# Experts stage: inner values weighted by token ahead of the down product, split-precision passes over 384 columns, one PSUM sum over all experts

**Trace summary.** One profiled execution on the slowest core, in us unless ns is written; L12 is line 12 of the kernel. 1 busy time (PEld: TensorE's weight loads), 2 busy tenths in 40 slices (PEclk: granted clock), 3 DMA queues, 4 the chain that ended last, 5 costly groups with the idle time before them and its releaser, 6 DMA issues. The chain is left out here.

```text
span 3088.5 us, 53507 instructions
## 1 busy us (share of the span) xinstructions
PE 2707.1 (88%) x15644; PEld 2327.4 (75%) x15644; DVE 2215.3 (72%) x7011; ACT 1877.1 (61%) x4021; POOL 755.5 (24%) x984
## 2 busy tenths in 40 slices
PE   8789999999999998899999999988876765676766
PEld 6578888888888887899999999856644644455555
DVE  4366676676676673666666666693759998999997
ACT  1255655555555653554545444475678996899986
POOL 0033443443443343110101010005012231323221
PEclk9899999999999999899999999999987887788888
DMA  8423322322322321100000000000000000000000
GB/s 323 129 71 75 77 63 72 77 65 71 77 67 68 77 69 31 64 1 0 0 0 0 0 0 0 1 0 0 0 0 1 6 8 3 8 6 8 6 9 14
DMA packets 100387, 119.55 MB, mean 39 GB/s; under 512 B 18525, under 2 KB 93557, under 8 KB 100022
## 3 DMA queue, kind: packets, MB, share of 16 engines
q1 hardware_dynamic: 99846, 117.37, 13.8%
q10 hardware_dynamic: 432, 0.99, 0.1%
HBM read 38.07 MB, written 4.72 MB: 14 GB/s over the span
## 5 line engine op out<-in xcount | busy, mean ns | idle before, releaser
L1060 ACT ACTIVATE moe_gel<-banks,moe_up_b 128x384 f32<-128x384 f32 x384 | 220.4, 581 | 390.9 <-PE banks L971 390.6
L1132 DVE SCALAR_TENSOR_TENSOR moe_hid<-banks,moe_up_b,moe_gel 128x384 f32<-128x384 f32 x384 | 232.5, 616 | 180.5 <-ACT moe_gel L1060 170.4
L563 PE MATMUL banks<-att_u_hi,att_m_lo 128*128 128x288 f32 x1024 | 331.7, 324 | 4.3 <-DVE att_z L830 2.9
L564 PE MATMUL banks<-att_u_hi,att_m_hi 128*128 128x288 f32 x1024 | 302.3, 295 | 0.0
L565 PE MATMUL banks<-att_u_lo,att_m_hi 128*128 128x288 f32 x1024 | 301.2, 294 | 0.0
L981 PE MATMUL banks<-moe_w_down,moe_hid 128*128 128x128 f32 x2304 | 290.5, 276 | 1.2
L981 PEld LDWEIGHTS banks<-moe_w_down,moe_hid 128*128 128x128 f32 x2304 | 282.6, 192 | 5.7 <-issue 4.9
L969 PE MATMUL banks<-moe_x_hi,moe_w_lo 128*128 128x384 f32 x768 | 274.0, 357 | 5.2 <-DVE moe_hid L1132 1.9
L971 PE MATMUL banks<-moe_x_hi,moe_w_hi 128*128 128x384 f32 x768 | 259.4, 338 | 0.0
L970 PE MATMUL banks<-moe_x_lo,moe_w_hi 128*128 128x384 f32 x768 | 259.0, 337 | 0.0
L512 POOL TENSOR_TENSOR att_zs<-att_z 128x576 f32<-128x576 f32 x128 | 201.4, 1594 | 192.5 <-ACT att_z L728 128.9
(11 more groups left out here) (365 smaller groups left out, 7392.6 us busy)
## 6 DMA issues: line engine op xcount, KB each, us to landing
x<-in_x SPq DMA_DIRECT2D x32, 858.0 KB, 4.8
att_kk<-att_k_hi SPq DMA_DIRECT2D x256, 72.0 KB, 2.1
att_kk<-att_k_lo SPq DMA_DIRECT2D x256, 72.0 KB, 2.1
att_qq<-att_q_hi SPq DMA_DIRECT2D x256, 72.0 KB, 2.1
att_qq<-att_q_lo SPq DMA_DIRECT2D x256, 72.0 KB, 2.1
out_tokens<-pat_final SPq DMA_DIRECT2D x24, 192.0 KB, 2.0
fold_w<-in_att_w SPq DMA_DIRECT2D x1, 2048.0 KB, 17.7
moe_w_up<-in_moe_up SPq DMA_DIRECT2D x8, 256.0 KB, 6.4
```

Source lines behind the costliest of these rows:

```text
L563: mm(out, w["m_lo"][:, m], u_hi[:, of_head(h)], start=h == 0, stop=False)
L564: mm(out, w["m_hi"][:, m], u_hi[:, of_head(h)], start=False, stop=False)
L1060: f(gel[c][:, :], bank[2 * c][:, 0:CHUNK], ACT.Gelu_apprx_sigmoid, bias=up_b[:, 4 * e + c:4 * e + c + 1]).then_inc(s["gelu"], 1)
L1132: v.scalar_tensor_tensor(out=hid[e % 2][:, c * CHUNK:(c + 1) * CHUNK], in0=bank[2 * c + 1][:, 0:CHUNK], scalar=up_b1[:, m:m + 1], in1=gel[ ...
```

**Old kernel.**

- median of 3 runs: 3090.69 us
- profiled execution, its own time: 3090.37 us
- its span in the trace: 3088.5 us
- mean granted clock of TensorE: 0.936 of full
- TensorE busy: 2707.1 us (88%)
- VectorE busy: 2215.3 us (72%)
- ScalarE busy: 1877.1 us (61%)
- GpSimd busy: 755.5 us (24%)
- first to last hid of the experts: 1250.3 to 1992.1 us

**Computes.**

```python
logits = x @ router_w + router_b
top_w, sel = jax.lax.top_k(logits, 2)
top_w = jax.nn.softmax(top_w, axis=-1)
tok_w = zeros((T, E)).at[arange(T)[:, None], sel].add(top_w)
# for every expert e (all 8 are computed for all tokens):
gu = x @ Wgu + bgu                     # 128 -> 512
gate, up = split(gu, 2)
act = (up + 1.0) * quick_gelu(gate)    # 256 inner values
acc = acc + (act @ Wd + bd) * w_e[:, None]
# pattern layer
top_in_acts, top_in_idx = jax.lax.top_k(input_acts, 64)   # of 512, per token
```

**Change tried.** The weight of a token for an expert is spread over all 128 partitions by a product of a 0/1 matrix (`choose`) with the transposed weights w3T, in float32r, over 384 columns, into bank 5. VectorE multiplies the inner values by it. ScalarE and GpSimd split the weighted values into a rounded part g_hi and a rest g_lo, as x was split before. The down product has the weights as stationary operand, in three float32r passes over 384 columns, and all experts add up in one bank; acc, its additions and the products with the identity are gone. The down product of an expert comes two experts behind its up product, those of experts 6 and 7 in the next step. The router's weights are finished one step earlier, by a tanh in place of the exp and reciprocal. The weights come in 14 pieces through four staging tiles, 8 for up, 4 for down, 2 for choose, where they had tiles of their own. In the pattern layer the place of a threshold is computed from the sum of signs rounded to an even number.

```diff
+                for p, (kind, k) in enumerate(pieces):
+                    if p >= 4:
+                        was, n = pieces[p - 4]
+                        sp.wait_ge(split[was], n + 1)
+                    sp.dma_start(stage[p % 4][0:rows, :], dram["moe_" + kind][:, k * PIECE:(k + 1) * PIECE]
...
+                def rest(i, e, c):
+                    pool.wait_ge(s["g_hi"], n + 1)
+                    nc.gpsimd.tensor_tensor(g_lo[e % 2][:, half_], hid[e % 2][:, half_], g_hi[e % 4][:, half_].bitcast(F32),
+                                            ALU.subtract).then_inc(s["g_lo"], 1)
...
+                def by_weight(i, par, e):
+                    pe.wait_ge(s["w3T"], i + 1)
+                    at_least(pe, s["weighted"], 16 * i + 2 * e)
+                    mm(bank[5][:, 0:CHUNK], choose[:, e * P:(e + 1) * P], w3T[par][:, :], start=True, stop=True
+                       ).then_inc(s["by_w"], 1)
...
                 def down(i, e):
-                    pe.wait_ge(s["hid"], 16 * i + 2 * e + 2)
-                    at_least(pe, s["acc"], 8 * i + e - 1)
-                    for t in range(NT):
-                        for c in range(2):
-                            last = mm(bank[4 + e % 2][:, t * P:(t + 1) * P],
-                                      hid[e % 2][:, c * CHUNK + t * P:c * CHUNK + (t + 1) * P],
-                                      w_down[:, (2 * e + c) * D:(2 * e + c + 1) * D], start=c == 0, stop=c == 1)
+                    pe.wait_ge(s["g_lo"], 16 * i + 2 * e + 2)
+                    out = bank[4][:, 0:CHUNK]
+                    for c in range(2):
+                        mm(out, d_lo[:, w], g_hi[e % 4][:, half_], start=False, stop=False)
+                        mm(out, d_hi[:, w], g_lo[e % 2][:, half_], start=False, stop=False)
+                        last = mm(out, d_hi[:, w], g_hi[e % 4][:, half_], start=False, stop=e == E - 1 and c == 1)
                     last.then_inc(s["down"], 1)
-
-                def finish(m):
-                    mm(bank[7][:, 0:CHUNK], bias3[:, :], w3T[:, :], start=True, stop=False)
-                    for t in range(NT):
-                        last = mm(bank[7][:, t * P:(t + 1) * P], acc[:, t * P:(t + 1) * P], core.ident,
-                                  start=False, stop=t == NT - 1)
...
+                def high(i, e, c):
+                    act.wait_ge(s["weighted"], n + 1)
+                    nc.scalar.copy(g_hi[e % 4][:, half_], hid[e % 2][:, half_]).then_inc(s["g_hi"], 1)
...
-                            for e in range(E):
-                                act.wait_ge(s_up[e], 16)
-                                nc.scalar.copy(w_hi[:, piece], w_up[:, piece]).then_inc(s["w_hi"], 1)
+                            for p, (kind, k) in enumerate(pieces):
+                                if kind == "up":
+                                    act.wait_ge(s_piece[p], 16)
+                                    nc.scalar.copy(w_hi[:, piece], stage[p % 4][:, :]).then_inc(s["w_hi"], 1)
...
+                def weighted(i, e, c):
+                    dve.wait_ge(s["by_w"], 8 * i + e + 1)
+                    dve.wait_ge(s["hid"], n + 1)
+                    tt(rows, rows, bank[5][:, 0:CHUNK], ALU.mult).then_inc(s["weighted"], 1)
...
-                def add(i, e):
-                    for t in range(NT):
-                            last = v.scalar_tensor_tensor(out=acc[:, cut], in0=src, scalar=w, in1=acc[:, cut],
-                                                          op0=ALU.mult, op1=ALU.add)
...
-                    ranked = chain.mark(v.tensor_scalar(togo_[:, :], sign_sums[:, 2 * NT:3 * NT], -0.5,
-                                                        float(sel.k - sel.width // 2), ALU.mult, ALU.add))
+                    ranked = chain.mark(v.tensor_scalar(togo_[:, :], sign_sums[:, 2 * NT:3 * NT], 0.5, TO_EVEN,
+                                                        ALU.add, ALU.add))
```

More of the change, by code:

```diff
@@ L50 @@
 C_RAMP = C_LOW + 1
-C_COLS = C_RAMP + NPROC
+C_PLACES = C_RAMP + NPROC
+C_COLS = C_PLACES + PLACES
 def constants():
@@ L893, in experts @@
         sb = core.tiles("moe", mem)
-        w_up, w_down = sb("w_up", P, E * 4 * P), sb("w_down", P, E * 2 * D)
         router, router_b, up_b = sb("router", P, E), sb("router_b", P, E), sb("up_b", P, 4 * E)
         w_hi, w_lo = sb("w_hi", P, E * 4 * P, dt=F32R), sb("w_lo", P, E * 4 * P, dt=F32R)
+        d_hi, d_lo = sb("d_hi", P, E * 2 * D, dt=F32R), sb("d_lo", P, E * 2 * D, dt=F32R)
+        stage = [sb(f"stage{i}", P, PIECE) for i in range(4)]
+        choose = sb("choose", ROWS, E * P, dt=F32R)
         x_hi = [sb(f"x_hi{i}", P, CHUNK, dt=F32R) for i in range(2)]
@@ L914, in experts @@
         hid = [sb(f"hid{i}", P, 2 * CHUNK) for i in range(2)]
[L915 to L920, removed]
+        g_hi = [sb(f"g_hi{i}", P, 2 * CHUNK, dt=F32R) for i in range(4)]
+        g_lo = [sb(f"g_lo{i}", P, 2 * CHUNK, dt=F32R) for i in range(2)]
+        pieces = ([("up", 0), ("choose", 0), ("choose", 1), ("up", 1)] + [("down", k) for k in range(4)]
+                  + [("up", e) for e in range(2, E)])
+        s_small, s_piece = core.sem("moe_small_in"), [core.sem(f"moe_piece_in{p}") for p in range(len(pieces))]
+        names = ("w_hi w_lo x_hi x_lo h_hi h_lo sq_hi sq_lo const_r b_hi b3 lnv b1 ch sq ssq rstd xn router gap half tokw w3_hi w3 w3T_ps w3T "
+                 "d_hi d_lo choose up gelu hid by_w weighted g_hi g_lo down out chain_a chain_b")
         s = {n: core.sem("moe_" + n) for n in names.split()}
@@ L928, in _ @@
                     sp.dma_start(dst[:, :], src).then_inc(s_small, 16)
-                for e in range(E):
[L930 to L933, removed]
+                split = {"up": s["w_lo"], "down": s["d_lo"], "choose": s["choose"]}
+                for p, (kind, k) in enumerate(pieces):
+                    if p >= 4:
+                        was, n = pieces[p - 4]
+                        sp.wait_ge(split[was], n + 1)
+                    rows = ROWS if kind == "choose" else P
+                    sp.dma_start(stage[p % 4][0:rows, :], dram["moe_" + kind][:, k * PIECE:(k + 1) * PIECE]
+                                 ).then_inc(s_piece[p], 16)
                 sp.dma_start(core.taps[:, :], dram["mem_conv"]).then_inc(core.mem_in, 16)
@@ new lines, in step @@
+                def step(j, par, a=True, b=True, c=True):
+                    i, m = j - 1, j - 2
+                    if a:
+                        pool.wait_ge(s["h_hi"], j + 1)
+                        at_least(pool, s["ch"], j)
+                        nc.gpsimd.tensor_tensor(h_lo[:, :], hT[:, bass.ds(j * CHUNK, CHUNK)], h_hi[:, :].bitcast(F32), ALU.subtract
+                                                ).then_inc(s["h_lo"], 1)
+                    if c:
+                        rest(m, E - 1, 1)
+                    if b:
+                        rest(i, 0, 0)
+                    if a:
+                        pool.wait_ge(s["sq_hi"], j + 1)
+                        at_least(pool, s["ssq"], j)
+                        nc.gpsimd.tensor_tensor(sq_lo[:, :], square[:, :], sq_hi[:, :].bitcast(F32), ALU.subtract
+                                                ).then_inc(s["sq_lo"], 1)
+                    if b:
+                        rest(i, 0, 1)
+                        for e in range(1, 3):
+                            rest(i, e, 0)
+                            rest(i, e, 1)
+                        rest(i, 3, 0)
+                    if a:
+                        pool.wait_ge(s["x_hi"], j + 1)
+                        at_least(pool, s["up"], 16 * (j - 1))
+                        nc.gpsimd.tensor_tensor(x_lo[par][:, :], xn[par][:, :], x_hi[par][:, :].bitcast(F32), ALU.subtract
+                                                ).then_inc(s["x_lo"], 1)
+                    if b:
+                        rest(i, 3, 1)
+                        for e in range(4, E - 1):
+                            rest(i, e, 0)
+                            rest(i, e, 1)
+                        rest(i, E - 1, 0)
@@ L957, in _ @@
+                three(pool, NCHUNK, step)
             @block.tensor
@@ L999, in step @@
                         up(i, bpar, 0)
+                        by_weight(i, bpar, 0)
+                    if c:
+                        down(m, E - 2)
                     if a:
@@ L1007, in step @@
                         up(i, bpar, 1)
-                        down(i, 0)
+                        by_weight(i, bpar, 1)
+                    if c:
+                        down(m, E - 1)
                     if a:
                         pe.wait_ge(s["sq_lo"], j + 1)
-                        at_least(pe, s["tokwT"], j - 1)
-                        at_least(pe, s["gap"], j)
+                        at_least(pe, s["w3T"], j)
                         mm(bank[7][:, 0:CHUNK], ones_m[:, :], sq_lo[:, :], start=True, stop=False)
@@ L1016, in step @@
                         up(i, bpar, 2)
-                        down(i, 1)
```

(140 more changed lines are left out.)

155 lines of the change are left out of this document (55 added, 100 removed).

**Outcome.** Change in run time: +0.23%.

The kernel after took 3098.41 us, the median of 11 runs (3096.59 to 3099.33), the kernel before beside it 3090.69 us (3084.27 to 3095.56, 11 runs). The ratio is 1.0023, with a 95% interval of 1.0014 to 1.0031: a little slower, where 3038 us was forecast.

The account below looks back on a forecast made before the run. TensorE was taken to bound the experts stage; 3090.7 - 76 (loop) + 19 (stalls) + 12 (start) - 8 (slow path) = 3038 us, between 3004 and 3078, with chances 0.83 faster, 0.05 within 0.3%, 0.12 slower.

Parts of the forecast that it names:

- The step that failed: Experts stage, per chunk: 48 down and 8 choose passes over 384 columns, 0.174 us apart, add 56 x 0.174 = 9.7 us.
- TensorE as the bound of the stage: Middle of the experts stage: TensorE, busy 99.43 of 100 us at a granted clock of 1.00, bounds it.
- The 48 passes of the down product at 0.174 us: Experts stage, per chunk: the new down product's 48 passes over 384 columns start 0.174 us apart.
- What falls away: Experts stage, removed per chunk: the down product, 12.1 us, and six records of acc with the identity, about 0.8 us.
- The stalls of 0.8 us a chunk: Experts stage: inner halves passing four engines in strict order, and up banks holding one expert, cost 0.8 us a chunk, +19 us.
- the loop's sum: Experts loop, per chunk: net -3.2 us of TensorE work (-76 us over 24), plus 0.8 us of stalls (+19 us).
- The slower start, +12 us: Start of the experts stage: four staging tiles make ScalarE wait for three further DMA rounds before its first gelu, +12 us once.
- The slow path, -8 us: Pattern layer: its slow path ran once, some 15 us; even rounding removes it if a tie caused it, counted half, -8 us.
- The rival: Experts stage: chain gelu to rest sets 4 us an expert, 32 us a chunk; kernel about 3130 us; chance of slower 0.12.

**Why the prediction was wrong.**

**The main cause.** The kernel came out at 3098.4 us and not at 3038 because the new by-weight products (eight a chunk, which spread the tokens' weights over the partitions) have 24 rows and stand between products on 128 rows. There one of them costs 0.57 us and not the 0.174 us of a full pass. With one that costs 0.47 and one that shares its surcharge with the bias product beside it, which is on 24 rows too, they take 4.1 us a chunk where 1.4 were counted: 2.7 too few, 65 us over 24 chunks. With their operands filled up with zeros to 128 rows, and nothing else changed, the intervals around them closed from 0.27, 0.37 and 0.28 us to 0.17 to 0.18, and the kernel took 3068.2 us beside 3086.9 for the one before; the bias product, left on 24 rows, kept its 0.26, 0.37 and 0.28.

The Trainium skill, TensorEngine Tiling (Array Packing), section Key Properties, says: "Changing tiling mode (not just tile) drains the TensorE". The trace fits this: 0.40 us more for a change to 24 rows and back, and the first product behind it is 0.44 us long and 0.28 us ahead of the next, as is the first product after a pause (0.45 and 0.28). That a product on 24 rows is such a change of mode no run shows. The Trainium skill, TensorE: Matmul & The Clock Gate, section LDWEIGHTS (loading the stationary operand), gives a 32-row weight load the time of a 128-row one; the loads' own lengths nearly agree (181 ns on 24 rows against 187 to 189), but the time stands ahead of them, 0.25 us on average for each by-weight load.

**The step that failed** was "That is 56 x 0.174 = 9.7 us": the price of a pass was read from passes on 128 rows and put on eight that have 24. The kernel before had one such product a chunk, the bias: 441 ns long in the rows by line where the full ones have 336, and 0.37 us from its start to the next.

**TensorE as the bound of the stage** was right: it is busy 100 of 100 us in the middle of the stage after the change (99.43 before), at a granted clock of 1.00 in both.

**The 48 passes of the down product at 0.174 us** were right (8.4 us); what is above that in their 9.3 us is mostly the late start behind the by-weight product (7 x 0.10 us).

**What falls away** was put at 12.9 us a chunk for the down product and the products with the identity. It was 10.8 + 0.7 us from start to start, and 11.9 with 0.4 less on the norm, the router and the transposes. The 12.1 us for the down product came from busy time, 0.126 us a record; its records are 276 ns long and overlap, and from start to start one takes 0.112 us. That is one us too many a chunk, 25 us over the kernel.

**The stalls of 0.8 us a chunk** came to 0.4 us in this kernel: TensorE was held up by its own changes of rows, and only three times a chunk did a weight load wait for the inner values, 0.2 us at most. They came in full once TensorE was faster. With the by-weight products on 128 rows a chunk took 31.0 us, 2.1 of them such waits; 1.0 us went when GpSimd's subtractions were cut to one column as well (30.0 us).

So the loop's sum was -3.2 + 0.8 = -2.4 us a chunk and the measured one +0.86. The difference of 3.3 us is 2.7 for the by-weight products and 1.0 for what falls away, less the 0.4 us of stalls that didn't come.

**The slower start, +12 us**, measured 16.3 us, but not for its reason alone. It was put down to further rounds of transfers through the four staging tiles. With a staging place for each piece the kernel took 3090.9 us, 7.5 less, so these rounds cost 7.5 us and not 12. The other 9 us were not in the sum: by the trace they go to the router's weights, whose transpose now stands ahead of the first up product and has TensorE idle for 19.7 us. That was read and not tried.

**The slow path, -8 us**, was counted as half of 15 us. It did vanish, and gave 26 us: the window with it lasted 56.5 us where those around it took 29.5 to 31.3. Beside the 15 us of its loop VectorE has 5.5 us without work ahead of it and 3.1 behind. But not by the even ranks: in the kernel before alone they changed nothing (ratio 1.0001), and without them the kernel after kept its time, 3098.1 us. Nothing else of the change touches the pattern layer but the experts' values, which are rounded otherwise; and with the kernel's pattern layer as it is and other values again from the experts (VectorE's weighting cut to one column) the slow path ran. So it vanished by luck of the values, without which the change would have cost some 34 us (7.7 + 26, an estimate).

**The rival** that was named, a chain of four engines setting a pace of 32 us a chunk, had the right pace, 31.95, by luck and for the wrong reason: TensorE was busy 100 of 100 us, and the chain hardly held it up.

**What to carry to other kernels.**

Price a new product by a row of its own shape, rows of the operands included: a small contraction between full ones may cost more than a full one, and zeros in the spare rows can be the cheaper way. Take the cost of pipelined products from start to start, never from their busy time. And before a gain outside the changed stage is put down to the change, look for paths that run only for some values: they come and go with the rounding.

**What the runs showed of the hardware.**

- A product on 24 rows between products on 128: 0.27, 0.37 and 0.28 us from start to start around it, 0.17 to 0.18 with 128 rows in all of them. Two products on 24 rows side by side have the surcharge once: 0.27, 0.28, 0.26 and 0.28 us.
- Some VectorE operations that begin while GpSimd's subtraction runs end 0.02 to 0.04 us after it. In the kernel with the by-weight products on 128 rows an addition of 24 columns in SBUF lasted 1.02 us in place of 0.18, in 23 of 24 chunks. With VectorE's weighting cut to one column a subtraction of 3 columns (0.69 us) and a conversion of 24 from integers (0.80 us) were held as well. Not held beside such a subtraction were operations that read PSUM (the weighting, 0.55 to 0.56 us in all 384 cases, 206 of them begun inside a GpSimd operation), the search for the eight largest of 8 columns (0.15 to 0.17 us), and another conversion of 24 columns from SBUF to SBUF (0.18 us).
- The Trainium skill, SBUF — State Buffer, section Terms, says of the port pair that the two engines share that it is held for the full instruction and that the loser "fully blocks". The trace agrees for the operations that were held. The Trainium skill, GPSIMD Engine Reference, section Key points, names operations with two SBUF inputs or in a 2-port mode as those concerned. The held addition and subtraction have two SBUF inputs; the held conversion has one, and whether it ran in such a mode no run shows.
- The slow path of the pattern layer has 5.5 us without work ahead of its loop and 3.1 us behind it in the kernel before, and 6.6 and 1.4 us in the kernel with the weighting cut to one column. What the engine does in them the traces don't show.
